# Attention and the last part in one block; the last transposes behind the first up-projection

### Which function is being tuned?

```python
x = L0_attn_x                                   # (8, 1024, 128), 16 heads of 8
x = layernorm(x + attention(x, w_qkv, w_proj, b_proj))
x = layernorm(x + ffn(x, ...))

def ffn(x):                                     # xf: 8192 rows of 128
    shared_out = silu(xf @ sw1) * (xf @ sw3) @ sw2          # 256 wide
    s = sigmoid(xf @ router_w.T)                            # 8 experts, top 2
    comb = gates of the two chosen experts, 0 elsewhere
    h = gelu(einsum('nd,edh->neh', xf, ew1))                # every expert, 128 wide
    y = einsum('neh,ehd->ned', h, ew2)
    return shared_out + einsum('ned,ne->nd', y, comb)
```

### Which lines change?

The two blocks become one: each engine runs its attention program and then its last program, without the meeting between them. The semaphores of both parts are held to the end, and two waits are written in place of the meeting: SyncE waits for all scores before it loads the gates of chunk 1 over `q_sb` and `k_sb`, and ScalarE waits for all weighings. TensorE issues `rise(0, 0)` right behind the last weighing, then the last four transposes, then the other rises. VectorE makes the halves of chunks 0 and 1 at the head of steps 3 and 7 of the last batch instead of at their end.

```diff
-            block = ctx.enter_context(nc.Block())
...
@@ tensor, attention
                     if not first:
                         bank_taken(b, 2 * STAGES - 1)
-                    if last:
-                        turn(it, OCH - 1)
                 unrolled(B, body)
-
-            @block.scalar
-            def _(act):
+                return turn
+
+            def scalar_attention(act):
@@ vector, attention
                     for w in range(2 * OCH):
                         it, o = b * 2 + w // OCH, w % OCH
+                        if last and w % STAGES == STAGES - 1:
+                            early = w // STAGES
+                            dve.wait_ge(q_stored, 16 * PRODUCTS * B)
+                            dve.wait_ge(k_stored, 16 * PRODUCTS * B)
+                            dve.tensor_copy(xh[:, early], x1T(early)).then_inc(x_hi_out, 1)
+                            dve.wait_ge(x_hi_out, early + 1)
+                            dve.tensor_tensor(xl[:, early], x1T(early), xh[:, early],
+                                              ALU.subtract).then_inc(x_lo_out, 1)
                         if not first:
                             front(b, w)
                         dve.wait_ge(pv, count(it, STEPS, NT * (o + 1)))
...
-                        if last and w % STAGES == STAGES - 1:
-                            (the same seven lines)
@@ last part
-            block = ctx.enter_context(nc.Block())
-            @block.sync
-            def _(sp):
+            def sync_tail(sp):
+                sp.wait_ge(scores, TRIPLES)
                 spread_comb(sp, 1)
...
-            @block.tensor
-            def _(pe):
+            def tensor_tail(pe, turn):
...
                 for u in range(CHUNKS):
                     for n in range(UPS):
                         rise(u, n)
+                        if u == 0 and n == 0:
+                            turn(ITS - 1, OCH - 1)
                         if u in FRONT_AT:
...
+                act.wait_ge(pv, ITS * STEPS)
                 for u in range(CHUNKS):
                     for s in range(SB):
                         act.wait_ge(up, UPS * u + 2 * s + 1)
...
+        with nc.Block() as block:
+            @block.sync
+            def _(sp):
+                sync_attention(sp)
+                sync_tail(sp)
+            @block.tensor
+            def _(pe):
+                tensor_tail(pe, tensor_attention(pe))
...
```

More of the change, by code:

```diff
@@ L713, in seq_postln_moe_kernel @@
             r_sb = sb("r_sb", [P, CT, GROUP], ctx=ctx)
[L714 to L721, removed]
-            block = ctx.enter_context(nc.Block())
+            scores = sem("scores")
+            exps = sem("exps")
+            pv = sem("pv")
+            o_mm = sem("o_mm")
+            o_out = sem("o_out")
+            o_tr = sem("o_tr")
+            recip = sem("recip")
+            o_norm = sem("o_norm")
             UNITS = ITS * STEPS * GROUP
@@ L741, in front_of, with sync_attention @@
                 return (b - 1) * CH + c, c, stage, 6 + (w + 1) % 2
-            @block.sync
-            def _(sp):
+            def sync_attention(sp):
                 def body(b, first, last):
@@ L782, in _, with gpsimd_attention @@
                 unrolled(B, body)
-            @block.gpsimd
-            def _(pool):
+            def gpsimd_attention(pool):
                 pool.memset(neg_half[:], -0.5).then_inc(consts, 1)
@@ L808, in _, with tensor_attention @@
                 unrolled(B, body)
-            @block.tensor
-            def _(pe):
+            def tensor_attention(pe):
                 def score_triple(k):
@@ L918, in _, with vector_attention @@
                                    ACT.Exp).then_inc(exps, 1)
-            @block.vector
-            def _(dve):
+            def vector_attention(dve):
                 chain = Chain(dve, f_step, FRONT_STEPS)
@@ L984, in seq_postln_moe_kernel @@
             o_t = sb("o_t", [P, 2, CT, C], ctx=ctx)
[L986 to L997, removed]
-            block = ctx.enter_context(nc.Block())
+            up = sem("up")
+            sig_h = sem("sig_h")
+            silu_out = sem("silu_out")
+            gated_out = sem("gated_out")
+            gelu_out = sem("gelu_out")
+            scaled = sem("scaled")
+            down = sem("down")
+            summed = sem("summed")
+            sum_tr = sem("sum_tr")
+            t_step = sem("t_step")
+            normed = sem("normed")
+            stored = [sem(f"t_stored{i}") for i in range(2)]
             DOWNS = 1 + E
@@ L1028, in _, with gpsimd_tail @@
                     sp.wait_ge(stored[u], CHUNKS // 2 * 16)
-            @block.gpsimd
-            def _(pool):
+            def gpsimd_tail(pool):
                 def split_lo(n):
@@ L1117, in _, with scalar_tail @@
                 turn_sum(CHUNKS - 1)
-            @block.scalar
-            def _(act):
+            def scalar_tail(act):
                 def split_hi(n):
@@ L1148, in _, with vector_tail @@
                                        ACT.Sigmoid).then_inc(sig_out, 1)
-            @block.vector
-            def _(dve):
+            def vector_tail(dve):
                 chain = Chain(dve, t_step)
@@ L1228, in _ @@
                 last_norm(CHUNKS - 1)
+        with nc.Block() as block:
[6 more added lines that the diff above has]
+                tensor_tail(pe, tensor_attention(pe))
+            @block.scalar
+            def _(act):
+                scalar_attention(act)
+                scalar_tail(act)
+            @block.vector
+            def _(dve):
+                vector_attention(dve)
+                vector_tail(dve)
+            @block.gpsimd
+            def _(pool):
+                gpsimd_attention(pool)
+                gpsimd_tail(pool)
 def kernel(L0_attn_x, L0_attn_w_qkv, L0_attn_w_proj, L0_attn_b_proj, L0_ffn_router_w, L0_ffn_router_bias,
```

### What does the profiler show before the change?

One profiled execution on the slowest core, in us unless ns is written; L12 is line 12 of the kernel. 1 busy time (PEld: TensorE's weight loads), 2 busy tenths in 40 slices (PEclk: granted clock), 3 DMA queues, 4 the chain that ended last, 5 costly groups with the idle time before them and its releaser, 6 DMA issues. The chain is left out here.

```text
span 1294.3 us, 19984 instructions
## 1 busy us (share of the span) xinstructions
PE 1242.8 (96%) x7964; PEld 487.4 (38%) x7964; DVE 470.7 (36%) x1306; ACT 1065.1 (82%) x935; POOL 97.0 (7%) x108
## 2 busy tenths in 40 slices
PE   8789999999999999999999999999998999999997
PEld 5422223323323332233223322332333656666664
DVE  4302003222221432232132323222232687767765
ACT  5589999999999999999999999999997343433332
POOL 1000000000001000000010000000000111111111
PEclk9979999999999999999999999999999999999999
DMA  6615102210402131040123103112201233333330
GB/s 229 193 34 164 53 29 82 82 38 30 135 30 67 50 115 38 29 136 29 46 71 115 38 29 117 48 38 95 66 10 52 87 139 147 116 134 125 147 138 25
DMA packets 48385, 108.25 MB, mean 84 GB/s; under 512 B 7456, under 2 KB 26784, under 8 KB 46240
## 3 DMA queue, kind: packets, MB, share of 16 engines
q1 hardware_dynamic: 47136, 102.72, 23.7%
q10 hardware_dynamic: 1152, 4.19, 1.0%
HBM read 73.08 MB, written 33.82 MB: 83 GB/s over the span
## 5 line engine op out<-in xcount | busy, mean ns | idle before, releaser
L917 ACT ACTIVATE p_sb<-psum 128x1536 f32<-128x1536 f32 (+1 forms) x683 | 919.6, 1624 | 10.9 <-PE psum L824 10.9
L841 PE MATMUL psum<-p_sb,v_w 128*32 128x512 f32 x4096 | 548.1, 607 | 0.1
L824 PE MATMUL psum<-q_sb,k_sb 32*128 32x512 f32 x2048 | 345.3, 498 | 30.7 <-ACT p_sb L917 23.5
L824 PEld LDWEIGHTS psum<-q_sb,k_sb 32*128 32x128 f32 x2048 | 128.9, 182 | 500.0 <-ACT p_sb L917 484.2
L1059 PE MATMUL psum<-parts,w_hi 128*128 128x512 f32 x384 | 179.7, 549 | 2.0 <-PEq L710 2.0
L1141 ACT ACTIVATE act_h<-psum 128x512 f32<-128x512 f32 x128 | 76.5, 597 | 122.0 <-PE psum L1059 120.3
L946 DVE COPY o_sb<-psum 128x512 f32<-128x512 f32 x64 | 44.3, 692 | 362.4 <-PE psum L841 362.4
L1081 PE MATMUL psum<-act_h,e 128*128 128x512 f32 x256 | 130.9, 594 | 1.0 <-DVE act_h L1167 0.8
L841 PEld LDWEIGHTS psum<-p_sb,v_w 128*32 128x32 f32 x4096 | 80.7, 108 | 127.4 <-issue 126.4
L1059 PEld LDWEIGHTS psum<-parts,w_hi 128*128 128x128 f32 x384 | 71.9, 191 | 72.8 <-issue 66.8
L949 DVE RECIPROCAL r_sb<-psum 128x16 f32<-128x16 f32 x64 | 16.5, 258 | 219.5 <-PE psum L849 219.5
(11 more groups left out here) (101 smaller groups left out, 707.5 us busy)
## 6 DMA issues: line engine op xcount, KB each, us to landing
q_sb<-q_rows SPq DMA_DIRECT2D x32, 512.0 KB, 3.4
qk_all<-comb_rows SPq DMA_DIRECT2D x8, 2048.0 KB, 6.9
q_rows<-parts SPq DMA_DIRECT2D x24, 512.0 KB, 5.1
k_rows<-parts SPq DMA_DIRECT2D x24, 512.0 KB, 5.1
k_sb<-k_rows SPq DMA_DIRECT2D x128, 96.0 KB
q_sb<-comb_rows SPq DMA_DIRECT2D x8, 1024.0 KB, 4.3
k_sb<-comb_rows SPq DMA_DIRECT2D x8, 1024.0 KB, 6.6
x_sb<-in_xT ACTq DMA_DIRECT2D x8, 512.0 KB, 5.8
```

What stands on the lines that cost most here:

```text
L824: mm = pe.matmul(psum[:, i % (2 * TRIPLE)], k_sb[rows, u, t * P:(t + 1) * P].bitcast(F32R), q_sb[rows, u, c * NC:(c + 1) * NC].bitcast(F32 ...
L841: mm = pe.matmul(psum[32 * j:32 * j + 32, 6 + o % 2], v_w[:, u, t, j, :], p_sb[:, (first_unit + j) % P_RING, :], start=(t == 0), stop=(t = ...
L917: act.activation(p_sb[:, at:at + len(units), :], psum[:, bank:bank + len(units), :], ACT.Exp).then_inc(exps, 1)
```

### How long did it take before?

| | |
|---|---|
| time, median of 3 | 1295.36 us (1294.71 to 1296.05) |
| the profiled execution's own time | 1295.96 us |
| its span | 1294.3 us |
| TensorE matmul busy | 1242.8 us (96%) |
| ScalarE busy | 1065.1 us (82%) |
| VectorE busy | 470.7 us (36%) |
| mean granted clock of TensorE | 0.991 of full speed |

### Did it help?

The edit hardly moved the run time (-0.37%).

The changed kernel takes 1290.98 us (median of 13 executions, 1287.75 to 1294.23), the kernel before 1294.81 us in the same set (13, 1292.56 to 1297.58). The ratio is 0.9963, with a 95% interval of 0.9951 to 0.9976: between 3.1 and 6.3 us faster; the two medians lie 3.83 us apart. The profiled execution took 1292.43 us; its span is 1290.8 us, against 1294.3 us before.

A forecast was written before the change was run, and what follows sets the result against it. TensorE was taken to set the time on both sides of the change. Idle time 2.8 us plus clock 1.7 us gave 4.5 us saved, so 1290.9 us was predicted, range 1289.6 to 1292.6.

The forecast's parts named there:

- The idle time: Between last weighing and first rise: TensorE's 3.55 us gap closes but for some 0.6 us of transposes, saving about 2.8 us.
- The clock: Behind the idle gap twelve rise matmuls take 4.53 us at clock 0.50, else 2.80; staying busy saves 1.7 us.
- No new wait: After the seam: ScalarE's first tanh, VectorE's first products and the table load end in time; earlier gate loads cost nothing.

### Why the prediction came out right, and where it was too sure

**The main cause, shown: TensorE no longer idles at the seam.** From the end of the last weighing to the start of the first down-projection there were 10.62 us before and 6.10 us after, and from there to the last norm the two traces are alike within 0.01 us. With the meeting of the engines left out but the old order kept, this stretch was 6.88 us and the kernel took 0.9974 of the time before (0.9962 to 0.9986). With the same single block but TensorE made to wait again for the halves of chunk 1, the gain was gone: 1.0003 (0.9990 to 1.0016). So it is the wait that cost, not the block: the meeting itself, from the end of VectorE's last operation to the first up-projection, took 0.33 us, against 0.04 us for a plain wait on the same operation.

**The idle time, forecast at 2.8 us.** The step said that the gap of 3.55 us between the last weighing and the first up-projection closes, but for 0.6 us of transposes and a short wait. Comparing traces with the clock at 1.00 on both sides, the stretch went from 9.10 us (a second trace of the kernel before) to 6.10 us: 3.0 us. By parts, 2.2 us of it came with the single block, where the first up-projection starts right behind the transposes, and 0.8 us more with the first up-projection and the halves of x moved. This step was right and 0.2 us small: twelve matmuls behind a gap take 3.04 us even at full clock, against 2.80 us where TensorE has had no gap, and the forecast counted that difference as clock.

**The clock, forecast at 1.7 us in every execution.** This is the step that was too sure. In the trace that the forecast was made from, the granted clock behind the gap read 0.50 (the 1.2 GHz level) and twelve matmuls took 4.53 us. It was read as a property of the kernel. The same kernel traced again had the same gap (3.53 us) with the clock at 1.00 and twelve matmuls in 3.04 us; so had a kernel with the same seam and eight further gaps behind it (3.54 us, 3.04 us), and so had the single block with TensorE made to wait (3.26 us, 3.07 us). Of the eight further gaps five were followed by a lower clock and three were not. The fall at the seam cost 4.53 - 3.04 = 1.5 us, and it comes in some of the executions: in one of the three traces with this seam. By the traces the gain is thus 3.0 us where the clock had stayed and 4.5 us where it had fallen. The measured gain, 3.1 to 6.3 us, holds the upper value and, at its edge, nearly the lower; the times do not say in what share of the executions the clock fell. The Trainium skill ("TensorE: Matmul & The Clock Gate", "Part 1: The HAM clock gate") says that the window over which the gate watches TensorE is free-running, so that one kernel has a different number of slow matmuls at its start from run to run. Here the difference between executions lies behind a gap late in the kernel, and agrees with it: 3.04 us in the second trace of the kernel before where the first had 4.53 us.

**No new wait.** The forecast said that ScalarE and VectorE would be in time for the fifth up-projection and the first down-projection, and that the gate loads, started under the last weighings, would cost nothing. Both held: in the changed kernel nothing stands between TensorE's pieces in the chain of waits from 994.23 us on to the first down-projection, a wait of 0.35 us for the copy to `o_sb` aside, which hides partly under the first up-projection, and nine matmuls beside the loads take 2.09 us, as without them.

**The total.** 1290.9 us was forecast and 1290.98 us measured. That it is so close is in part luck: the term for the clock does not hold in every execution, and the forecast took 4.5 us off a median of three executions of 1295.36 us; with thirteen executions that median was 1294.81 us, and the gain between the medians was 3.8 us.

**Small parts alone are below what the times can show.** With two blocks kept and only the halves of x made sooner, the stretch at full clock was shorter by 9.10 - 8.05 = 1.05 us, and the time only reads 0.9991 (0.9981 to 1.0002). Two blocks with six matmuls put into the idle time read 0.9994 (0.9984 to 1.0005); whether they save the clock was not settled, since the trace without them can also show it at 1.00.

### What carries over to other kernels?

Where two parts of a kernel are divided by a meeting of all engines, look at what the bounding engine does between its last instruction of one and its first of the next; a tail of small work on another engine (here a copy, a division and two halves, 3.2 us) becomes idle time of the bounding one. Most of it went once the engines no longer met (2.2 of 3.0 us), and the rest once the first independent work of the next part was issued right behind the last of this one. Time such a change by a stretch between two fixed events of the trace, since scatter elsewhere in the kernel (here 3 us) can be as large as the gain. And take one trace's granted clock behind a short gap as one draw: trace the kernel more than once before counting it in full.

### What did the runs show of the hardware?

The clock that TensorE is granted behind a gap of about 3.5 us is not settled by the program: behind the same gap between the same instructions it was 0.50 in one trace and 1.00 in two others. In one execution a gap made eight times by the same instructions was followed by a clock under 1.00 five times (0.56, 0.62, 0.69, 0.75 and 0.50 in windows of 3 us) and by 1.00 three times; the falls came behind the first, third, fifth, seventh and eighth, and why they alternate is open. A fall cost 1.5 us at the seam, and 1.6 us four times and 2.7 us once behind those eight gaps. Shorter gaps of 1.5, 2.48 and 3.26 us, each with four transposes in it, were each followed by 1.00 in their one trace. At full clock the first twelve rise matmuls took 3.03 to 3.07 us behind a gap and 2.80 us without one. Two loads of 1 MB into the buffers of the scores, at 406 GB/s, left the matmuls beside them at 2.09 us for nine.
